# The last linear layer on raw rows with its norm folded into the weight, router logits from raw rows, and a new issue order

## The edit

Nothing of attention is touched but eight GpSimd normalisations interleaved with it. Router: the weight is multiplied by a centring matrix (identity less 1/128), so logits come from raw x1 rows, scaled by 1/sqrt(var + eps) when they are taken from PSUM; the mean then drops out. For the last sequence, the raw residual rows are turned and multiplied first (`base`), and the attention sums' share is added through the product of output projection and centred router weight. The gated rows are made in one step from x1 with scale and bias, instead of in two through `xn2`. The loads of `x2` no longer wait for the gated rows. Last stage: its second norm is not applied; raw rows are turned (`t4`), the layer's matrix is centred, and its result is scaled row by row as it is added (`add_out`). The masks move from GpSimd to VectorE. Both issue orders are found again, with new durations, a landing time behind each fetch, and the best of 300 and of 1500 randomised list schedules. TensorE runs 24 more matmuls whose results are not used, ahead of the last stage.

```diff
-FIRST_AT = {28: ("project", 0), 34: ("project", 1), 40: ("moments", 0), 44: ("moments", 1), 50: ("power", 0), 56: ("scales", 0),
-            **{60 + 2 * i: ("normal", i) for i in range(KB)}}
+FIRST_AT = {28: ("project", 0), 34: ("project", 1), 40: ("moments", 0), 44: ("moments", 1), 50: ("power", 0), 56: ("scales", 0)}
...
+                    e_link(nc.gpsimd.tensor_tensor(root, t, root, ALU.mult))
+                    e_link(nc.gpsimd.tensor_tensor(u, r["mv2"][:, c, 0], root, ALU.mult))
+                    nc.gpsimd.tensor_scalar(r["nt2"][:, 2, c], u, -1.0, None, ALU.mult).then_inc(scales_ready, 1)
 
...
+    for trial in range(trials):
+        key = {i: rank[i] + (6000 * rng.standard_normal() if trial else 0.0) for i in items}
+        free = dict(dve=0.0, act=0.0, pe=0.0, pool=0.0, lag=0.0)
+        missing = {i: len(items[i][3]) for i in items}
+        ready = {i: items[i][2] for i in items}
+        ways = [i for i in items if not missing[i]]
...
+        late = k >= K0
+        if late:
+            items["rb", k] = ("pe", 1500, 0, [("reciprocal", 0)] + [("divide", k - 1)] * (k > K0))
+            items["divide", k] = ("dve", 700, 0, [("rb", k)])
+            items["base", k] = ("pe", 1000, 0, [("columns", k), ("fold", 2)])
+        items["project", k] = ("pe", 1500, 0, [("divide", k)] * late + [("add", k - 4)] * (k >= 4))
+        items["add", k] = ("dve", 720, 0, [("project", k)] + [("turned", k)] * late)
+        items["moments", k] = ("dve", 1550, 0, [("add", k)])
+        items["turned", k] = ("pe", 1200, 0, [("add", k)] * (not late) + [("take", k - 2)] * (k >= 2))
         items["columns", k] = ("act", 600, 0, [("turned", k)] + [("logits", k - 2)] * (k >= 2))
-        items["logits", k] = ("pe", 1300, 0, [("columns", k)])
-        items["take", k] = ("dve", 220, 0, [("logits", k)])
+        items["logits", k] = ("pe", 1000, 0, [("columns", k), ("fold", 2)] + [("base", k), ("divide", k), ("fold", 4)] * late)
+        items["take", k] = ("dve", 450, 0, [("logits", k), ("scales", group[k])])
...
+    return list_schedule(items, 150, 300, 300)
...
+        nc.vector.tensor_tensor(r["nt2"][:, 0, c], r["rs2"][:, c], gate[:, c], ALU.mult)
+        nc.vector.tensor_tensor(r["nt2"][:, 1, c], r["nt2"][:, 2, c], gate[:, c], ALU.mult)
         nc.vector.tensor_copy(r["slot"][:, c], col[:, 4, c]).then_inc(sems["slot_ready"], 1)
...
-    STAGES = [("g", "pool", 5200, None), ("m0", "dve", 1450, None), ("p0", "pool", 1050, None), ("n0", "dve", 750, None), ("a0", "act", 1700, ("mixed", XE)), ("t3", "pe", 900, ("x3", 1)),
-              ("x3", "act", 620, ("s", DEEP)), ("u", "pe", 1100, ("ut", 1)), ("ut", "act", 620, ("s", DEEP)), ("s", "pe", 1100, ("te", 1)),
-              ("te", "act", 1260, ("mixed", DEEP)), ("mask", "pool", 1300, None), ("mixed", "pe", 1100, ("mix", 1)),
-              ("mix", "dve", 3000, None), ("p1", "pool", 1050, None), ("n1", "dve", 750, None), ("a1", "act", 1700, ("t4", DEEP)), ("t4", "pe", 900, ("x4", 1)),
-              ("x4", "act", 620, ("f", DEEP)), ("f", "pe", 1100, ("add", 1)), ("add", "dve", 700, None)]
+    STAGES = [("g", "pool", 5200, [], None), ("landed", "lag", 1500, ["g"], None), ("m0", "dve", 1450, ["landed"], None),
+              ("p0", "pool", 1050, ["m0"], None), ("n0", "dve", 700, ["p0"], None), ("a0", "act", 1650, ["n0"], ("mixed", XE)),
+              ("t3", "pe", 900, ["a0"], ("x3", 1)), ("x3", "act", 600, ["t3"], ("s", DEEP)), ("u", "pe", 900, ["x3"], ("ut", 1)),
+              ("ut", "act", 600, ["u"], ("s", DEEP)), ("s", "pe", 1200, ["ut"], ("te", 1)), ("te", "act", 1260, ["s"], ("mixed", DEEP)),
+              ("mask", "dve", 690, ["te"], None), ("mixed", "pe", 1750, ["mask"], ("mix", 1)), ("mix", "dve", 1400, ["mixed"], None),
+              ("m1", "dve", 1500, ["mix"], None), ("p1", "pool", 1050, ["m1"], None), ("n1", "dve", 520, ["p1"], None),
+              ("t4", "pe", 900, ["mix"], ("x4", 1)), ("x4", "act", 600, ["t4"], ("f", DEEP)), ("f", "pe", 1200, ["x4"], ("add", 1)),
+              ("add", "dve", 1400, ["f", "n1"], None)]
     items = {}
     for j in range(CHUNKS):
-        for at, (name, engine, time, held) in enumerate(STAGES):
-            items[name, j] = (engine, time, 0, [(STAGES[at - 1][0], j)] * (at > 0))
+        for name, engine, time, after, held in STAGES:
+            items[name, j] = (engine, time, 0, [(a, j) for a in after])
             if held and j >= held[1]:
                 items[name, j][3].append((held[0], j - held[1]))
-    return list_schedule(items, 150, 150)
+    return list_schedule(items, 180, 150, 1500)
 
 
 LAST_ORDER = last_plan()
...
@@ -1290,10 +1314,6 @@
                          rows[:, CH * k:CH * k + CH, X1:X1 + D]).then_inc(x1_out, 16)
         sp.wait_ge(x1_out, 16 * CHUNKS)
         for j in range(CHUNKS):
-            if j < CHUNKS - 1:
-                sp.wait_ge(row_ready, CH * (j + 1))
-            else:
-                sp.wait_ge(row_by_dve, CH)
             for q in range(B):
...
+            if k >= K0:
+                dve.wait_ge(t2_psum, k + 1)
             nc.vector.tensor_tensor(x1, x1, psProj[k % 4].rearrange("p (i d) -> p i d", i=CH), ALU.add).then_inc(x1_ready, 1)
-            dve.wait_ge(x1_ready, k + 1)
-            router.moments(dve, k)
...
             dve.wait_ge(lg_psum, k + 1)
-            nc.vector.tensor_tensor(lg[:, CH * k:CH * k + CH, :], psT2[k % 2][:, 0:CH * E].rearrange("p (u e) -> p u e", e=E),
-                                    brb[:, :].unsqueeze(1).to_broadcast([P, CH, E]), ALU.add).then_inc(lg_taken, 1)
+            dve.wait_ge(scales_ready, 1 + [k in g for g in GROUPS].index(True))
+            c = slice(CH * k, CH * k + CH)
+            link(nc.vector.tensor_tensor(lg[:, c, :], psT2[k % 2][:, 0:CH * E].rearrange("p (u e) -> p u e", e=E),
+                                         rs2[:, c].unsqueeze(2).to_broadcast([P, CH, E]), ALU.mult))
+            nc.vector.tensor_tensor(lg[:, c, :], lg[:, c, :], brb[:, :].unsqueeze(1).to_broadcast([P, CH, E]), ALU.add).then_inc(lg_taken, 1)
 
         dve.wait_ge(wts_in, 16 * n_later)
+        nc.vector.tensor_scalar_add(centre[:, :], ident[:, :], -1.0 / D)
         for name, i in ROUTE_ORDER:
...
                 add(i)
+            elif name == "moments":
+                dve.wait_ge(x1_ready, i + 1)
...
@@ -1424,15 +1444,23 @@
             elif name == "place":
                 dve.wait_ge(pos_psum, i + 1)
                 router.place(dve, i, psPos[:, KB * E * i:KB * E * i + KB * E].rearrange("p (u e) -> p u e", e=E))
-            elif name == "fold":
+            elif name == "fold" and i == 0:
                 dve.wait_ge(fold_psum, 1)
                 nc.vector.tensor_copy(aqk[:, :], psFold[:, 0:P])
+                nc.vector.tensor_copy(wot[:, :], psFold[:, 2 * P:3 * P])
                 nc.vector.tensor_tensor(wft[:, :], psFold[:, P:2 * P], dis[:, :], ALU.add).then_inc(fold_ready, 1)
+            elif name == "fold" and i == 2:
+                dve.wait_ge(fold_psum, 2)
+                nc.vector.tensor_copy(wfc[:, :], psFold[:, 0:P])
+                nc.vector.tensor_copy(wrc[:, :], psFold[:, P:P + E]).then_inc(fold_ready, 1)
+            elif name == "fold" and i == 4:
+                dve.wait_ge(fold_psum, 3)
+                nc.vector.tensor_copy(wow[:, :], psFold[:, 0:E]).then_inc(fold_ready, 1)
             elif name == "gated_last":
                 dve.wait_ge(slot_ready, B)
                 for u in range(TILES - CH, TILES):
-                    nc.vector.tensor_scalar(rows[:, u, XG:XG + D], xn2[:, u, :], gate[:, u:u + 1], None,
-                                            ALU.mult).then_inc(row_by_dve, 1)
+                    nc.vector.tensor_scalar(rows[:, u, XG:XG + D], rows[:, u, X1:X1 + D], nt2[:, 0, u:u + 1], nt2[:, 1, u:u + 1],
+                                            ALU.mult, ALU.add).then_inc(row_by_dve, 1)
         dve.wait_ge(back_psum, 1)
         nc.vector.tensor_copy(back[:, :], psBack[:, 0:TILES]).then_inc(back_ready, 1)
 
...
-            nc.vector.scalar_tensor_tensor(nt[:, z, 1, c], mv[:, z, c, 0], -1.0, t, ALU.mult, ALU.mult).then_inc(nt_ready[z], 1)
+            if z == 0:
+                nc.vector.scalar_tensor_tensor(nt[:, z, 1, c], mv[:, z, c, 0], -1.0, t, ALU.mult, ALU.mult).then_inc(nt_ready, 1)
+
+        def mask(j):
+            dve.wait_ge(ee_ready, j + 1)
+            nc.vector.tensor_tensor(ee[:, j % DEEP], ee[:, j % DEEP], samet[:, :].unsqueeze(1).to_broadcast([P, CH, P]),
+                                    ALU.mult).then_inc(em_ready, 1)
 
         def mix(j):
             dve.wait_ge(mix_psum, j + 1)
...
             dve.wait_ge(f_psum, j + 1)
             if j >= 2:
                 dve.wait_ge(res_out[j % 2], 16 * B * (j // 2))
-            nc.vector.tensor_tensor(res[:, j % 2, :, :], x2[:, CH * j:CH * j + CH, :],
-                                    psOut.rearrange("p (i d) -> p i d", i=CH), ALU.add).then_inc(res_ready, 1)
+            for i in range(CH):
```

(136 more changed lines are left out.)

52 lines of the change are left out of this document (19 added, 33 removed).

## The program it belongs to

```
x = x + attention(layernorm(x))                    # 16 heads, causal, alibi
n = layernorm(x); logits = n @ Wr + br             # 8 experts
gate, idx = max, argmax of softmax(logits)         # kept while the expert has a place (512 each)
x = x + gate * expert_idx(gate * n)                # relu(in @ W1 + b1) @ W2 + b2
n = layernorm(x); t = softmax(tanh(q k / sqrt(128)))   # q, k = n Wq', n Wk', over the 4 rows of a place
x = x + t @ n
n = layernorm(x)
x = x + n @ weight' + pooled(n) @ disha            # folded to one 128x128 matrix, n @ (weight' + dis)
```

## The kernel as it stood

| what | before |
|---|---|
| time, median of 3 runs | 701.05 us (700.6 to 701.3) |
| the profiled execution: its own time, its span | 700.41 us, 698.6 us |
| busy PE, DVE, ACT, POOL, whole span | 528.6, 494.8, 440.2, 246.1 us |
| routing: first to last indirect write | 519.36 to 569.37 us |
| first fetch of the last stage | 599.26 us |
| busy from 600 us to the end: PE, DVE, ACT, POOL (sum of ten rows by 10 us) | 54.4, 51.7, 47.5, 58.0 us |
| granted TensorE clock, 520-540, 600-630, 650-660 us | 0.50, 0.50, 1.00 |

### One profiled run, no edit

How to read it: one execution, slowest core, us unless ns; L and a number is a source line. 1 busy time by engine, 2 the same in 40 slices (tenths; PEclk the granted TensorE clock), 3 DMA queues, 4 the chain that set the end, 5 groups by cost and what they waited for, 6 DMA issues and landing times. The chain is left out here.

```text
span 698.6 us, 13620 instructions
## 1 busy us (share of the span) xinstructions
PE 528.6 (76%) x4834; PEld 246.1 (35%) x4834; DVE 494.8 (71%) x993; ACT 440.2 (63%) x802; POOL 246.1 (35%) x339
## 2 busy tenths in 40 slices
PE   3674889899999889899889889887565439036775
PEld 2441233332333223333333332321364327024564
DVE  4999778799888888799878879860184406227773
ACT  1970378678878778778777877878252405035774
POOL 2562012222222225322345221234146640588730
PEclk9996599999999999999999999999865559656878
DMA  7389435476325233204132203100322445100013
GB/s 177 97 172 283 100 103 133 125 188 196 98 35 117 57 69 81 57 6 85 38 58 52 55 6 86 43 8 4 87 68 87 129 144 221 61 24 16 8 30 92
DMA packets 66755, 61.11 MB, mean 87 GB/s; under 512 B 12113, under 2 KB 56050, under 8 KB 66676
## 3 DMA queue, kind: packets, MB, share of 16 engines
q1 hardware_dynamic: 58000, 53.97, 30.7%
q10 hardware_dynamic: 6128, 2.90, 1.6%
q0 software_dynamic: 2560, 3.38, 1.6%
HBM read 33.03 MB, written 29.85 MB: 90 GB/s over the span
## 5 line engine op out<-in xcount | busy, mean ns | idle before, releaser
L898 DVE TENSOR_REDUCE neg_max<-bank 128x2 f32<-128x1024 f32 (+2 forms) x320 | 342.0, 1114 | 60.4 <-PE bank L811 56.4
L929 ACT ACTIVATE probs<-ring 128x512 f32<-128x512 f32 (+4 forms) x485 | 302.1, 677 | 72.5 <-PE ring L839 60.0
L839 PE MATMUL ring<-q_operand,k_operand 56*128 56x512 bf16 (+3 forms) x768 | 163.0, 331 | 19.5 <-ACT probs L929 14.9
L860 PE MATMUL sums<-probs,v_all 128*9 128x512 f32 (+3 forms) x1536 | 161.3, 492 | 5.4 <-POOL probs L966 4.0
L966 POOL TENSOR_SCALAR_AFFINE_SELECT probs<-probs 128x512 f32<-128x512 f32 x128 | 80.9, 638 | 211.3 <-ACT probs L929 210.8
L811 PE MATMUL bank<-k_operand,q_operand 54*128 54x512 bf16 (+3 forms) x768 | 142.7, 340 | 7.0 <-DVE v_all L596 5.3
L839 PEld LDWEIGHTS ring<-q_operand,k_operand 56*128 56x128 bf16 x768 | 50.3, 94 | 148.2 <-ACT probs L929 103.3
L805 PE MATMUL bank<-masks 64*128 64x128 bf16 (+2 forms) x768 | 71.4, 225 | 7.0 <-DVE neg_max L898 5.8
L811 PEld LDWEIGHTS bank<-k_operand,q_operand 54*128 54x128 bf16 x768 | 45.8, 97 | 23.6 <-DVE neg_max L898 12.0
L805 PEld LDWEIGHTS bank<-masks 64*128 64x128 bf16 x768 | 36.1, 96 | 41.4 <-DVE neg_max L898 28.8
L1340 POOL DMA_INDIRECT early<-expert_out,back x32 | 32.6, 1018 | 38.7 <-issue 38.7
(11 more groups left out here) (173 smaller groups left out, 660.5 us busy)
## 6 DMA issues: line engine op xcount, KB each, us to landing
q_operand<-q_rows SPq DMA_DIRECT2D x64, 96.0 KB, 3.8
k_operand<-k_rows SPq DMA_DIRECT2D x32, 192.0 KB, 4.5
q_rows<-early SPq DMA_DIRECT2D x36, 128.0 KB, 2.4
k_rows<-early SPq DMA_DIRECT2D x36, 128.0 KB, 2.4
expert_rows<-fill SPq DMA_DIRECT2D x16, 257.0 KB, 4.3
rows<-expert_rows SPq DMA_DIRECT2D x8, 514.0 KB, 6.4
weighted_sums<-osum SPq DMA_DIRECT2D x128, 18.0 KB
sums_in<-in_L_attn_x SPq DMA_DIRECT2D x4, 512.0 KB, 7.5
```

Source lines behind the costliest of these rows:

```text
L839: last = nc.tensor.matmul(psS[:, bank, w * j:w * j + w], k_op[rows, buf, p, P * kb:P * kb + P], q_op[rows, buf, c, p, q0:q0 + w], start=Tr ...
L860: last = nc.tensor.matmul(psO[32 * i:32 * i + HD + 1, q0:q0 + w], v_all[:, n, kb, i, :], probs[:, u % NPROBS, i // 2, i % 2, 0:w], start=u ...
L898: nc.vector.tensor_reduce(neg_max[:, n % 2, slot, kc, :, pairs[0]:pairs[-1] + 1, t % CH], src, AX.X, ALU.max, negate=True).then_inc(a_read, 1)
L929: nc.scalar.activation(dst, src, ACT.Exp).then_inc(ring_read, 1)
```

## Measured

New time over old: 0.9879, so faster.

| what | before | after |
|---|---|---|
| time, median of 18 runs each | 700.58 us (697.5 to 706.1) | 693.15 us (686.6 to 697.4) |
| ratio, 95% interval | | 0.9879 (0.9853 to 0.9906) |
| span of the profiled execution | 698.6 us | 691.4 us |
| last copy of attention's sums (start) | 495.06 us | 496.90 us |
| first indirect write; end of the last | 519.36; 569.36 us | 517.83; 569.48 us |

The change makes the kernel 1.2% faster (0.9 to 1.5%), about 8.5 us, where 18 were forecast. The last stage carries most of the gain.

What follows compares the result with a forecast made beforehand. Routing was taken as set by GpSimd's 32 indirect row writes, the last stage as having no full engine, with VectorE becoming fullest. Sum: 701 - 5 (routing) - 13 (last stage) = 683 us, 8 times in 10 between 675 and 692.

Steps and rivals of the forecast that it cites:

- The first power one fetch earlier: Last stage: the new order with a landing lag puts GpSimd's first power, at 614.70 us before, one fetch earlier (5 us).
- The size of the last stage: Last stage: overlapping gains from order, masks, dropped second apply and clock, counted together as 13 us off.
- some 5 us at the very end: Last stage's end: apply, a power and the moments leave each chunk's path from mix to output, some 5 us.
- some 8 us ahead of it: Last stage before its very end: earlier first power, masks off GpSimd and a warmer clock, some 8 us.
- no engine full in the last stage: Last stage: no engine is full before; VectorE becomes the fullest after, with some 5 us masks and 5 us split add.
- Routing: Routing: ScalarE's apply leaves the way to the logits, most of GpSimd's 6.79 us write hole closes; net 5 us earlier.
- a first write held back by the folded weight: Routing: fold and VectorE links delay the first write 4 us; part of the 708 us slower case (slower: 0.04).
- The masks: Last stage: masks, 10.1 us of GpSimd, move to VectorE, which pays some 5 us for them.
- The clock: Last stage: idle matmuls warm the clock, 0.5 at the stage's start before; worth perhaps 2 us.

## Looking back

### Why the prediction was right in its direction and wrong in size

**What made the kernel faster.** The time came down by 1.2%, from 700.6 to 693.2 us, and its main cause is the last stage's new issue order. With nothing changed but that order (a landing time modelled behind each fetch, the best of 1500 randomised schedules) the stage from first fetch to end took 93.7 us instead of 99.3, and the kernel took 0.5% less time (ratio 0.9948, 0.9904 to 0.9991). With the new arithmetic alone, in the old order, the stage took 99.9 us and the ratio was 0.9971 with 1 in its interval. With both, and routing as well, it took 91.7 us. Most of the difference, 6.0 of 7.7 us, lies behind the last chunk's mix (the step that adds the small attention's result to x): five output additions were left there before, 2 to 3 us apart, and two after. What the arithmetic adds under the new order, some 2 us in these profiles, is less than the 3.3 us by which stages of one code differ, and was not resolved. A smaller part of the gain, about 2 us, is routing's.

**The first power one fetch earlier: right, but it did not carry on.** The forecast had GpSimd's first power at 610 us instead of 614.7. It came at 609.9, and ScalarE's first apply at 611.8 instead of 618.3. At the end of the last mix, 1.7 us of this lead was left (83.0 us behind the first fetch, before 84.7).

**The size of the last stage: the failed step.** The forecast was 13 us off; the profiles show 7.7, and with the last stage alone changed the timed ratio was 0.9913, about 6 us. The sum had some 5 us at the very end, for the second apply, a power and the statistics that leave each chunk's way to the output, and some 8 us ahead of it, for the earlier power, the masks and the clock. The 5 at the end came, as 6.0, but in part by luck: dropping those steps in the old order made the part behind the last mix 2.2 us longer (16.9 against 14.7), and it took an order with fewer additions left there to get them. The 8 us ahead of it came as 1.7. The forecast began with no engine full in the last stage, which holds only as an average: before, VectorE was busy 9.4 of the 10 us from 654.26 us. It then named VectorE as the engine that becomes the fullest and put no price on it. Two things are seen that took from the rest. One is VectorE's time: it was busy 23.1 of the 27 us from 661 to 688 us, against 19.9 before, and with the last norm's statistics left out the stage took 84.8 us, against 88.4 in a kernel that has them and ran at a like clock. The statistics had left the chain, but they had not left the engine that bounds the end of the stage. ScalarE's 13.2 us of second applies were freed on an engine with room. The other goes with the clock, as told below. How they share the missing 6 us was not measured.

**Routing: right in sign, smaller than forecast, for another reason.** The forecast was 5 us, mostly from closing a hole of 6.8 us in GpSimd's indirect writes, in which it had GpSimd wait for rows that ScalarE scales. That reading was wrong. In both kernels the power of the last chunk stands first in GpSimd's queue there, and it waits for VectorE's statistics, which ended at 544.97 us, 0.1 us ahead of it, in the kernel before. Taking work off ScalarE could not close this hole: measured from attention's last copy, those statistics ended after 49.9 us before and 51.1 us after, and the hole stayed, at 7.1 us, with rows ready 5.7 us ahead of their write. With that one power moved behind four of the writes, routing took 3.1 us less and the hole became two waits of 2 us. With routing alone changed the ratio was 0.9952, 1.2 to 5.5 us, and the profiles give about 2 us. What I feared, a first write held back by the folded weight, did not come: it started 20.9 us behind attention's last copy, where it had been 24.3. Of these 3.4 us, 1.6 are a power that stood ahead of the first write before and now stands behind five of them.

**The masks: cheaper than forecast.** They cost VectorE 5.5 us, as estimated, and the split adds 3.5 us more (9.0 against 5.5 us), but its busy time in the stage rose by 3.4 us only. The 5.6 us between came from its short 128x4 instructions, whose four groups fell from 3.8, 3.8, 3.7 and 3.7 us to 2.8, 2.6, 2.7 and 1.3 us: the last by half since the second norm needs no bias now, and the rest because no mask on GpSimd holds them up (told at the end).

**The clock.** I gave the idle matmuls 2 us. The granted clock from 600 to 610 us was 0.83 instead of 0.50, but from 640 to 650 us it was 0.50, where it was 0.66 before. Their worth was not measured by itself. What a low clock there goes with can be read from kernels whose last stage is one code: from 40 to 55 us behind the first fetch the clock was 0.52 in the changed kernel and 0.86 in the one with the power moved, and the last mix ended 83.0 and 79.8 us behind the first fetch. With only the last stage changed the two figures were 0.53 and 81.4 us, so the clock of that stretch is not all of it. No run changed the clock alone: this is seen and not tested.

**The range.** 675 to 692 us just missed 693.15. It stood too close around a sum of terms that all assumed the shortened way would be the way that ends last.

### What to carry to other kernels

Price a step that leaves the chain of a chunk twice: by what it frees on the way, and by whether its engine is the one that is full at the end; here the same statistics were worth 3.6 us on the second count. An engine that is busy half of a stage can still be full for 10 us of it: look at short stretches. With in-order queues, new arithmetic and a new order are one change, so measure each alone: here the order was worth 5.6 us of the stage by itself, and the arithmetic nothing that could be seen without it. When a wait stays after the data come earlier, look at which item stands first in the waiting engine's queue, before looking for a slower producer, and check in the code which semaphore it waits for: the releaser that a profile names is inferred.

### What the runs showed that I had not expected

**Short VectorE instructions stretch to the length of a GpSimd mask.** Timeline of the kernel before, VectorE and then GpSimd:

```profile
650.76 0.61 DVE L1482 SCALAR_TENSOR_TENSOR early<-bank,inv,early 128x128 f32<-128x128 f32 x2
...
659.27 0.16 DVE L1468 SCALAR_TENSOR_TENSOR nt<-ve,rs 128x4 f32<-128x4 f32 x1
659.46 1.25 DVE L1469 TENSOR_TENSOR nt<-nt,rs 128x4 f32<-128x4 f32 x1
660.75 0.16 DVE L1470 SCALAR_TENSOR_TENSOR nt<-nt,rs 128x4 f32<-128x4 f32 x1
```

```profile
650.76 1.28 POOL L1352 TENSOR_TENSOR ee<-ee,samet 128x512 f32<-128x512 f32 x1
...
659.43 1.27 POOL L1352 TENSOR_TENSOR ee<-ee,samet 128x512 f32<-128x512 f32 x1 [0.20 <-ACT ee L1764]
```

An instruction on 128x4 elements takes 0.16 us, but 1.25 us when it starts just behind a mask, and ends as the mask ends. The same happened at 643.31, 655.10 and 675.20 us (1.27, 1.24 and 1.25 us). With the new order alone, masks still on GpSimd, one such instruction took 3.23 us, until two masks in a row were over:

```profile
648.33 3.23 DVE L1518 TENSOR_TENSOR nt<-nt,rs 128x4 f32<-128x4 f32 x1
```

```profile
649.06 2.48 POOL L1401 TENSOR_TENSOR ee<-ee,samet 128x512 f32<-128x512 f32 x2
```

The one that reads one operand from PSUM, at 650.76, kept its 0.61 us for two under a mask. With the masks on VectorE the group L1497 took 162 ns on average, where L1469 took 234. The Trainium skill, SBUF — State Buffer, section "Who interferes with whom", says that a VectorE instruction with two inputs in SBUF contends with a GpSimd instruction that reads SBUF, and that `tensor_scalar`, with one, can contend in a mode that takes both ports. The trace agrees with the first, with the 1.25 us above. The instruction at 643.31 us is such a `tensor_scalar`, and took 1.27 us; which mode it ran in, no run here shows.

**A wait that no record explains.** In the changed kernel VectorE stood still for 6.2 us ahead of placing the third sequence, though the last matmul it needed is recorded as over at 532.6 us:

```profile
541.04 0.22 DVE L1204 TENSOR_REDUCE early<-early 128x8 f32<-128x64 f32 x1 [6.20 <-remote]
```

The matmuls' ends are modelled, so TensorE may in truth have been late. The kernel with the writes ahead of the power has the same wait, 5.55 us. It holds up the third sequence's rows in both, and what makes it was not found and not tested.

**One program, ends of attention 3 us apart.** The start of attention's last copy lay between 495.06 and 498.41 us in eight profiles: 495.06 to 496.28 where attention was that of before, 495.51 to 498.41 where it was that of the change. A profile's span alone does not tell a 2 us effect. The length of a stage leaves this out, but it is no exact measure either: one last stage took 91.7, 90.4 and 88.4 us, the old one 99.3 and 98.4.
